# The FFN's middle activations transposed by one DMA a block in place of TensorE transposes and a ScalarE copy

## The diff under test

The eight transposes and the ScalarE copy are gone. SP issues one transposing DMA a block, g_q to g_T, both in SBUF, 128x1024 bf16 (256 KB). It stands in SP's program order after the loads for a later block and before the store of the same block's result, behind which the next one follows. The down product waits for that DMA, and so does VectorE before it overwrites g_q for the next block.

```diff
@@ sync
                         load(*block_of(turn, u, 6))
+                        b = block_of(turn, u, -8)[0]
+                        if b.exists(n_blocks):
+                            need(sp, gq_done, b, n_blocks)
+                            need(sp, fl2_mm, b + -1, n_blocks)
+                            sp.sem_inc(g_asked, 1)
+                            sp.dma_start_transpose(g_T[:].rearrange("p (c t) -> p c t", c=FC), g_q[:]).then_inc(g_turned, 16)
                         b, _, v = block_of(turn, u, -8)
                         if b.exists(n_blocks):
                             need(sp, y_done, b, n_blocks)
@@ tensor
-                def ff_turn_mid(b, over_before):
-                    if b.exists(n_blocks):
-                        need(pe, gq_done, b, n_blocks)
-
-                        need(pe, up_done, b + 1, n_blocks, 2)
-                        if not over_before:
-                            need(pe, out_step, b + -1, n_blocks, OUT_STEPS, 1)
-                        dst = bank_ff[:].bitcast(BF16)
-                        for c in range(FC):
-                            mm = pe.transpose(dst[:, c * P:(c + 1) * P], g_q[:, c * P:(c + 1) * P], ident_b[:])
-                        mm.then_inc(ft2_mm, 1)
-
                 def ff_down(b, over):
                     if b.exists(n_blocks):
-                        need(pe, gT_done, b, n_blocks)
+                        need(pe, g_turned, b, n_blocks, 16)
                         if over:
                             need(pe, out_step, b + -1, n_blocks, OUT_STEPS, 1)
+                        else:
+                            need(pe, up_done, b + 1, n_blocks, 2)
@@ tensor, body
-                        if s == 2:
-                            ff_turn_mid(fresh + -2, heads_over(turn, u - 1))
@@ scalar, body
-                        b = fresh + -2
-                        if s == 2 and b.exists(n_blocks):
-                            need(act, ft2_mm, b, n_blocks)
-                            act.activation(g_T[:], bank_ff[:].bitcast(BF16), ACT.Identity).then_inc(gT_done, 1)
@@ vector
                 def ff_quantised(b, rounded, tmp, top, dst, done):
                     if b.exists(n_blocks):
                         need(dve, rounded, b, n_blocks, 2)
+                        if dst is g_q:
+                            need(dve, g_turned, b + -1, n_blocks, 16)
                         dve.tensor_tensor(grouped(dst[:]), grouped(tmp[:]), per_group(top[:]), ALU.min).then_inc(done, 1)
```

More of the change, by code:

```diff
@@ L553, in main @@
         fa_step, fa_pow, fa2_step, fa2_pow, fq_step = (sem(n) for n in ("fa_step", "fa_pow", "fa2_step", "fa2_pow", "fq_step"))
-        ft1_mm, fl1_mm, ft2_mm, fl2_mm = (sem(n) for n in ("ft1_mm", "fl1_mm", "ft2_mm", "fl2_mm"))
-        hT_done, up_done, gelu_done, gT_done = (sem(n) for n in ("hT_done", "up_done", "gelu_done", "gT_done"))
+        ft1_mm, fl1_mm, fl2_mm = (sem(n) for n in ("ft1_mm", "fl1_mm", "fl2_mm"))
+        hT_done, up_done, gelu_done, g_asked, g_turned = (sem(n) for n in ("hT_done", "up_done", "gelu_done", "g_asked", "g_turned"))
         gq_step, gq_pool, gq_done, out_step, y_done = (sem(n) for n in ("gq_step", "gq_pool", "gq_done", "out_step", "y_done"))
```

## The computation

```python
x = x + _L0_xattn_ref(_layernorm(x, axis=-1), ctx_2048, ...)   # 16 heads of 128
x = x + _L0_ffn_ref(_layernorm(x, axis=-1), ...)

def _L0_ffn_ref(...):
    x = bf16_round(inputs)
    h = mx_layernorm(x, ln_w, ln_b)
    h = mx_linear(h, W1, b1)        # 256 -> 1024
    h = mx_gelu(h)                  # 1024 wide
    h = mx_linear(h, W2, b2)        # mx_quant(h), then 1024 -> 256
    return bf16_round(x + h)
```

## The kernel as it stood

| what | value |
|---|---|
| median time | 1227.76 us |
| span of the profiled execution | 1226.1 us |
| PE / DVE / ACT / POOL busy | 1094.3 / 977.0 / 704.5 / 676.1 us |
| 500 to 700 us: PE / DVE / ACT / POOL busy | 194.01 / 168.42 / 128.27 / 121.84 us |
| 1150 to 1227 us: PE / DVE / ACT / POOL busy | 29.90 / 55.42 / 13.90 / 42.90 us |
| mean granted clock of TensorE, 500 to 700 and 1150 to 1227 us | 0.99 and 0.53 |
| middle transposes (L842) | 256, 219 ns each, issued about 55 ns apart at full clock |
| ScalarE copy to g_T (L954) | 32, 1017 ns each |
| chain that ended last, by engine | PE 61%, DVE 12%, issue 8%, POOL 7%, ACT 4% |
| DMA traffic after the loading of weights | 5 to 19 GB/s |

### Its profile

One profiled execution on the slowest core, in us unless ns is written; L12 is line 12 of the kernel. 1 busy time (PEld: TensorE's weight loads), 2 busy tenths in 40 slices (PEclk: granted clock), 3 DMA queues, 4 the chain that ended last, 5 costly groups with the idle time before them and its releaser, 6 DMA issues.

```text
span 1226.1 us, 28929 instructions
## 1 busy us (share of the span) xinstructions
PE 1094.3 (89%) x10577; PEld 751.0 (61%) x10631; DVE 977.0 (80%) x2159; ACT 704.5 (57%) x986; POOL 676.1 (55%) x783
## 2 busy tenths in 40 slices
PE   6726999999999999999999999999999999997444
PEld 5624566666666666666666666666666666665322
DVE  5876777777788888888788887888888887775686
ACT  2412565655666666666666666666666677775121
POOL 2534333335466665666555665666666665556663
PEclk9867999999999999999999999999999999998755
DMA  9300000000000000000000000000000000000000
GB/s 371 102 13 18 19 10 10 10 10 10 10 6 14 15 14 15 14 11 15 16 15 13 7 15 15 15 15 14 15 14 6 6 6 6 6 6 5 9 9 18
DMA packets 19323, 28.14 MB, mean 23 GB/s; under 512 B 1825, under 2 KB 17777, under 8 KB 18161
## 3 DMA queue, kind: packets, MB, share of 16 engines
q1 hardware_dynamic: 19184, 26.26, 6.3%
HBM read 22.06 MB, written 4.19 MB: 21 GB/s over the span
## 4 chain that ended last, share of the span: by engine, by line
PE 61%; DVE 12%; issue 8%; POOL 7%; ACT 4%; DVEq 1%; POOLq 0%; ACTq 0%
PE bank L680 20%; PE bank L753 11%; PE bank L724 10%; PE bank L708 5%; PE bank L738 5%; PE bank L791 2%; PE bank L766 2%; PE bank L851 1%; DVE q_l L1241 1%; PE bank L807 1%; DVE row_sum L1276 1%; PE bank L779 1%; PE bank L829 1%; POOL ln_out L1009 1%; ACT a_h L948 1%
## 5 line engine op out<-in xcount | busy, mean ns | idle before, releaser
L904 ACT ACTIVATE p_T<-bank 64x1024 f16<-64x1024 f16 x128 | 130.3, 1018 | 111.7 <-PE bank L766 110.1
L753 PE MATMUL bank<-wo_h,a_h 128*128 128x256 f16 x512 | 141.4, 276 | 10.3 <-DVE q_l L1241 7.1
L1108 DVE TENSOR_TENSOR a_l<-bank,a_h 128x512 f16<-128x512 f32 x128 | 87.8, 686 | 77.5 <-ACT a_h L948 77.5
L753 PE MATMUL bank<-wo_l,a_h 128*128 128x256 f16 x512 | 141.2, 276 | 0.0
L753 PE MATMUL bank<-wo_h,a_l 128*128 128x256 f16 x512 | 141.1, 276 | 0.0
L1041 POOL TENSOR_TENSOR shifted<-scores,row_max 128x512 f32<-128x512 f32 x64 | 66.8, 1044 | 122.6 <-DVE row_max L1260 122.6
L914 ACT ACTIVATE q_h<-bank,vecs 128x512 f16<-128x512 f32 x128 | 88.0, 688 | 61.9 <-PE bank L680 61.6
L1108 DVE TENSOR_TENSOR v_l<-bank,v_h 128x512 f16<-128x512 f32 x128 | 87.7, 685 | 37.8 <-ACT v_h L930 37.1
L1265 DVE SCALAR_TENSOR_TENSOR k_l<-bank,vecs,k_h 128x512 f16<-128x512 f32 x128 | 95.1, 743 | 16.6 <-ACT k_h L932 16.6
L932 ACT ACTIVATE k_h<-bank,vecs 128x512 f16<-128x512 f32 x128 | 87.5, 684 | 36.3 <-PE bank L680 36.3
L738 PE MATMUL bank<-p_T,v_h 128*128 128x128 f16 x1024 | 100.2, 220 | 5.2 <-DVE wT L1284 3.0
(11 more groups left out here) (198 smaller groups left out, 3460.9 us busy)
## 6 DMA issues: line engine op xcount, KB each, us to landing
wT<-in_x_dram SPq DMA_DIRECT2D x32, 128.0 KB, 2.1
out_dram<-y_out SPq DMA_DIRECT2D x32, 128.0 KB, 1.7
c_in<-in_ctx_dram SPq DMA_DIRECT2D x30, 128.0 KB, 2.0
raw_k<-in_L_xattn_ki_w_dram SPq DMA_DIRECT2D x1, 2048.0 KB, 7.9
w_raw<-in_L_ffn_W_dram SPq DMA_DIRECT2D x2, 1024.0 KB, 15.7
raw_q<-in_L_xattn_q_w_dram SPq DMA_DIRECT2D x1, 2048.0 KB, 16.5
raw_v<-in_L_xattn_vi_w_dram SPq DMA_DIRECT2D x1, 2048.0 KB, 17.6
raw_o<-in_L_xattn_o_w_dram SPq DMA_DIRECT2D x1, 2048.0 KB, 24.8
```

Of the source, the lines that this page charges most:

```text
L753: mm = pe.matmul(bank_o[:, 0:DIM], a[:, quad % 2, h, s * P:(s + 1) * P], w[:, head * DIM:(head + 1) * DIM], start=h == 0 and i == 0, stop= ...
L904: act.activation(dst, src, ACT.Identity).then_inc(p_out, 1)
L1108: dve.tensor_tensor(dst, src, high, ALU.subtract).then_inc(done, 1)
```

## A guess before measuring

TensorE was taken to bound the kernel from about 270 to 1100 us. 1227.8 - 10.5 saved there + 13 lost in the tail gave 1230 us; 1231 us was named, as a longer DMA costs more than a shorter saves, range 1218 to 1258.

## Measured

The kernel needs nearly the same time, 0.45% more.

The changed kernel takes 1233.60 us (median of 4 runs, 1232.68 to 1233.97), the kernel before in the same comparison 1227.86 us. The ratio is 1.0045 with a 95% interval of [1.0031, 1.0059]: 5.7 us slower. It lies in the predicted range, 2.6 us above the 1231 us that were named.

A forecast was written before the change was run, and what follows sets the result against it.

The forecast's parts named there:

- The transposes' work in the heads: From about 270 to 1100 us, 0.5 us a block in roughly 25 blocks: 12.5 us of TensorE work goes, 10.5 us saved.
- TensorE is busy 194 of 200 us: Between 500 and 700 us; the ground for saying TensorE bounds the kernel from about 270 to 1100 us.
- ScalarE's copy off the path in the heads: From about 270 to 1100 us, ScalarE's copy, 1.02 us a block, is off the path.
- The DMA hidden in the heads: From about 270 to 1100 us, 10.5 us lie between g_q and the down product, so the transposing DMA is hidden.
- The DMA's duration: Transposing 256 KB takes about twice the 2.5 us of a plain load: 5 us (4 to 8).
- The last three blocks pay 10 us: In the tail, with no other work beside them, they pay about 3 to 4 us each, 10 us in all.
- The wait for the previous y_out in SP's order: In the tail the DMA also waits for the previous block's y_out, which ends 1.2 us after g_q.
- The six blocks before them pay 3 us: Ahead of the last three blocks: about 0.5 us each, 3 us in all.
- the slack, read as 3.5 us: In the six blocks before the last three: about 3.5 us of slack in their 12.6 us period.
- The sign: Whole kernel: slower by over 0.2% at 0.50, faster by over 0.2% at 0.35, within 0.2% at 0.15.
- the prediction's own way to the other side: The transposing DMA lands in 3 us, the tail loses only 4 us, and the time is 1221 us.

## Review

### Why the prediction was right in its direction and wrong in two terms

The main cause of the measured outcome, 5.7 us slower: the eight transposes had cost nothing through the heads, so that taking them away gained almost nothing there, and in the last three blocks, where only the FFN runs and each block's path has hardly any slack, the way over the DMA is longer than the way over TensorE and ScalarE, 3.2 to 4.8 us from g_q to the down product in place of 2.2 us. These three blocks lost 5.7 us; with the DMA issued ahead of the previous block's store the kernel took 2.6 us less, and the other 3.1 us are the 1.0 us or so by which each path is longer even then. With no transposition at all the kernel took 1225.62 us, 2.4 us under the kernel before: that little was there to gain.

- The transposes' work in the heads, 12.5 us, of which 10.5 us were to be saved: wrong. 1.5 us came, and 0.9 us was left of it when the last blocks began. The work did go (TensorE's busy time fell by 12.7 us), and became idle time. The next instruction of TensorE is the q product of the next head, which goes to the PSUM bank that VectorE's v_l (the low part of the head's v product) still has to read: its waits for v_l were 1.7 us in 3 before and 9.3 us in 27 after. "TensorE is busy 194 of 200 us" was taken as "each of its instructions counts", but in all 24 heads with transposes the q product started 0.05 to 0.08 us after v_l ended, and 0.05 to 0.06 us after it without them. v_l is late there because in 11 of these heads ScalarE's gelu (1.06 us) and its table load (1.28 us) stand ahead of the v_h that it needs, and in 13 because it follows row_max (0.69 us) in VectorE's own order. With the gelu replaced by a plain copy and row_max by a memset, in both kernels, v_l ended 0.46 to 1.36 us ahead of the q product where the transposes still stood, the removed transposes brought 11.25 us in 24 blocks, and the DMA version won by 6.0 us. Even the 1.5 us are not shown to be TensorE's: they came in three steps, each with a 0.3 us idle gap of VectorE that the kernel before had and the changed one had not, and whose reason is open.
- ScalarE's copy off the path in the heads: right. No gain is seen from its 30.2 us.
- The DMA hidden in the heads: right. 25 of 32 down products never waited, and the pace with the DMA was that of no transposition at all.
- The DMA's duration, estimated at 5 us (4 to 8): too long, it lands in 3.0 us, 0.5 us over the 2.5 us worked out for a plain copy of that size. The Trainium skill (VectorE: DVE Perf Modes, The three transpose paths) gives 1309 ns for the DMA transpose of one 128x128 bf16 tile. Eight of those in a row would be 10.5 us, as an estimate from that figure. This case's one DMA of eight such tiles landed in 3.0 us, so the figure isn't to be multiplied by the tiles.
- The last three blocks pay 10 us: right in kind, too much in size. They paid 5.7 us with the DMA at 3.0 us. The wait for the previous y_out in SP's order, 1.2 us by the prediction, was 1.6 us in block 29 and 1.0 us in block 31 with the store's issue, and undoing it gave 2.6 us back. They were said to have no other work beside them; in blocks 29 and 30 VectorE's rounding for the next block does run beside, and hid the old path with 0.2 us to spare, which is why the kernel without any transposition gained only in the last one, 2.1 us.
- The six blocks before them pay 3 us: wrong with the DMA's duration. Their period was 12.66 us before and after (VectorE's up at 1185.91 and 1198.57, then at 1184.99 and 1197.65), so the slack, read as 3.5 us, was enough.

So two errors, 9 us too much gain and 7 us too much loss, nearly cancelled, and the total came out at 1231 against 1233.6. The sign was luck too: with the DMA at its true 3.0 us the prediction's own way to the other side gave 1221 us, faster than before. It failed because the 10.5 us were never there to save (and the last blocks lost 5.7 us where it had 4). What was read rightly is that the tail pays and the heads hide the DMA; the total and its sign deserve little credit.

### What to carry to other kernels

Before counting an instruction's time as saved, look at what its engine does next, and when all that this next instruction waits for (an operand, or the reader of the bank it writes) is done: if that is only as the removed instruction ends, nothing is saved, however busy the engine. Work moved from an engine to a DMA was free here where there was slack of several microseconds, and was paid at the end of the program, where the path had hardly any: 1.0 us more of path cost about 1.0 us in each of the last three blocks, and the wait for a store ahead of the DMA in its queue 2.6 us more. There, keep the short path or issue the DMA before anything else in its queue. A busy share says how full an engine is, not whether it is what the others wait for.

### What the runs showed of the hardware

- A transposing DMA of 128x1024 bf16 (256 KB) within SBUF landed 3.0 us after its issue, where a plain load of 128 KB took 2.0 to 2.2 us. It occupied SP's queue for 1.24 us, against 0.34 us for a plain store, and made some 1056 packets, 33,788 more over the run (53111 against 19323).
- 8.3 MB more of such traffic slowed nothing that these traces show: the plain loads landed in 2.0 to 2.2 us as before, and the heads ran at the pace of the kernel without it.
- TensorE's eight transposes, issued 55 ns apart, cost 0.45 us at the granted clock of 1.0 (2.4 GHz); from the start of the first to the end of the last it was 0.61 us. In the tail, where it mostly waits and the mean granted clock was 0.53, the same stretch was 1.03 us.
